# Two-batch attention products on the two halves of TensorE's rows, with q and k tables of half the size

## The chip, the cores and the metric

The kernel runs on one core of a Trainium2 chip. The metric is the device time of one execution in microseconds (us). Before the change the median of three runs was 1541.83 us (1538.89 to 1542.16).

## What is computed

The reference is a transformer block in fp32 on x of shape (8, 512, 128): attention with a relative bias, a mixture of experts, causal attention without that bias, and the mixture again. The change is in the attention alone, which is used twice (attention "a" with the bias, attention "m" with a plain causal mask):

```python
q, k, v = x @ Wq.T + bq, x @ Wk.T + bk, x @ Wv.T + bv     # 16 heads of 8 columns
sim  = einsum('bhid,bhjd->bhij', q, k)                    # 512 x 512 per head and batch
sim  = sim + transpose(rel_emb[rp_bucket], (2, 0, 1)) * SCALE
attn = softmax(sim + causal, axis=-1)
out  = einsum('bhij,bhjd->bhid', attn, v) @ Wo.T + bo     # x = x + out
```

## The kernel before

**Terms and rows.** q and k have to be multiplied in more than bf16 precision. Each is split into three bf16 parts, and six products of parts ("terms") of 8 rows each are stacked on the contraction axis of TensorE: 48 rows. `qs[par]` and `ks[par]` hold these rows for one batch, [128, 16 heads, 512], twice (`par` is the batch's parity). Three more rows of q (from `MROW`) carry the negated row maximum in three bf16 parts, against ones in k. Twelve more (`CORNER`) mask the corners of the diagonal blocks. The remaining rows are zero on one side and cost nothing but room.

**Row products and column products.** For each head the scores are made twice. The row products (`rows`, L680) put queries on the partitions of three PSUM banks, four matmuls of 512, 384, 128 and 256 columns. VectorE (DVE) adds the bias and takes the row maximum (L930). The column products (`cols`, L694) put keys on the partitions of three other banks, four matmuls of the same widths, with the maximum already subtracted by the three extra rows. TensorE then adds the bias or mask into the same banks (L268: 16 matmuls on 32 columns of the array each in attention a; L313: four 128x128 matmuls in attention m). ScalarE (ACT) takes the exponential into `prob` (L806, three instructions a head). Each bank exists once, so a head's product waits until the head before it has been read: `exp_done` from ACT for columns, `row_read` from DVE for rows.

**The order.** `step(b)` on every engine works on the column side of batch b and the row side of batch b+1, head by head; steps run from -2 to 8. Step -2 makes the tables of batch 0. Step -1 has row products only, step 7 column products only, steps 0 to 6 have both. After the head's products a table `SLOTS` places small uses of one shared bank: projections of x, transposes, the output projection. `values` (L712, 16 fp32 matmuls on 32 columns of the array each, four heads at once) follows heads 4, 8, 12 and the next step's head 0.

**The way of q and k.** ACT rounds q and k to parts (L859), POOL or DVE makes the rests. SP stores each part to DRAM (L485, 6 stores a batch), then per half of the heads clears the maximum rows (L453) and loads the stack: three DMAs for q (two of them broadcast one stored part to three or two terms) and three for k (L448), so that a half takes seven DMAs with the clearing one. The maximum goes from ACT to DRAM (L834) and from there to its rows in q (L458), once for heads 0 to 7, once for heads 8 to 15. The SP queue is in order: stores, clears, loads, maxima and, in attention a, the expert weights (L464, L473) follow each other. At the start of an attention DVE fills `ks[0]`, `qs[0]` and `ks[1]` (L1052, L1053, L1014) and POOL `qs[1]` (L566), SP loads the corner rows (L204), and in attention a it stores the bias vectors (L181) and spreads them (L191).

## Time and profile before

| | us |
|---|---|
| median of three runs | 1541.83 |
| the profiled execution | 1543.84 |
| its span on the core | 1542.1 |
| TensorE busy | 1180.5 (77%) |
| VectorE busy | 1029.4 (67%) |
| ScalarE busy | 832.2 (54%) |

The profiled execution lies 2.0 us over the median, and its span is 1.7 us shorter than its own time. The matmul's busy time is a modelled one and overlaps. Attention a takes about the span's first 485 us, attention m the stretch from about 750 to 1225 us; the two mixtures of experts take the rest.

### The profile page before, as it was taken

Reading aid. Unit: us, or ns where it says so; the run is one execution under the profiler, and the core shown is the slowest. Engines: PE = TensorE matmul, PEld = TensorE weight load, DVE = VectorE, ACT = ScalarE, POOL = GpSimd, SP = SyncE. Lnnn points to the kernel's source line nnn. Section 1 sums busy time; section 2 is a strip of 40 time slices with the busy share of each in tenths; the row PEclk is TensorE's granted clock in tenths of the full one; section 3 lists DMA queues with packets and bytes.
Section 4 is the critical chain, followed back from the end, with each engine's and each line's share of the span. In section 5 each row is a group of like instructions: output and inputs, shape, how many; then the busy total and the mean of one; then the engine's idle time right before and its main releaser. Section 6 shows DMA issues by size and latency. Waiting matters only on the chain. (4 is left out here: it accounts for less than half of the span.)

```text
span 1542.1 us, 28070 instructions
## 1 busy us (share of the span) xinstructions
PE 1180.5 (77%) x9712; PEld 765.8 (50%) x9830; DVE 1029.4 (67%) x3397; ACT 832.2 (54%) x1644; POOL 686.7 (45%) x791
## 2 busy tenths in 40 slices
PE   1269999999984789997325789999998526999970
PEld 0124555555443567886212445555555325887850
DVE  5577887788722945765366878788884174776772
ACT  2116766666562766775111556776766325776740
POOL 4113554554213446771256544344421227773276
PEclk9969999999996898999756999999999757999985
DMA  4733344443202206998234133322220035888222
GB/s 99 118 58 87 93 125 125 112 131 110 53 30 80 78 22 163 257 219 185 70 83 98 41 69 79 75 65 62 63 58 24 21 137 124 249 247 208 76 78 73
DMA packets 107498, 159.88 MB, mean 104 GB/s; under 512 B 22358, under 2 KB 77206, under 8 KB 104086
## 3 DMA queue, kind: packets, MB, share of 16 engines
q1 hardware_dynamic: 96220, 136.81, 32.1%
q0 software_dynamic: 9984, 20.47, 7.5%
q8 instruction: 79, 1.29, 0.4%
q10 hardware_dynamic: 1152, 0.79, 0.3%
q14 instruction: 63, 0.52, 0.1%
HBM read 111.82 MB, written 46.19 MB: 102 GB/s over the span
## 5 line engine op out<-in xcount | busy, mean ns | idle before, releaser
L930 DVE CUSTOM_DVE_ANT_0 a_row_ps<-a_row_ps,a_rowbias 128x512 f32<-128x512 f32 (+3 forms) x512 | 234.7, 525 | 74.9 <-PE a_row_ps L680 44.5
L930 DVE CUSTOM_DVE_ANT_0 m_row_ps<-m_row_ps,m_rowmask 128x512 f32<-128x512 f32 (+3 forms) x512 | 233.9, 526 | 57.8 <-PE m_row_ps L680 31.0
L806 ACT ACTIVATE a_prob<-a_col_ps 128x512 f32<-128x512 f32 (+1 forms) x384 | 174.4, 528 | 84.7 <-PE a_col_ps L268 82.6
L806 ACT ACTIVATE m_prob<-m_col_ps 128x512 f32<-128x512 f32 (+1 forms) x384 | 174.3, 527 | 75.6 <-PE m_col_ps L313 74.1
L680 PE MATMUL m_row_ps<-m_ks,m_qs 128*128 128x384 bf16 (+3 forms) x496 | 112.0, 320 | 56.7 <-DVE m_rowmax L930 28.4
L680 PE MATMUL a_row_ps<-a_ks,a_qs 128*128 128x384 bf16 (+3 forms) x492 | 104.4, 320 | 56.8 <-DVE a_rowmax L930 28.8
L1586 DVE TENSOR_TENSOR f_hl<-f_hid,f_hh 128x512 fp32r<-128x512 f32 x124 | 92.3, 769 | 66.1 <-ACT f_hh L1434 64.5
L1236 POOL DMA_INDIRECT f_xg<-x_rows,f_index x92 | 100.6, 1094 | 62.1 <-PE f_turn_ps L1321 31.3
L1236 POOL DMA_INDIRECT g_xg<-x_rows,g_index x92 | 98.8, 1074 | 42.2 <-issue 23.5
L1586 DVE TENSOR_TENSOR g_hl<-g_hid,g_hh 128x512 fp32r<-128x512 f32 x124 | 83.9, 695 | 45.7 <-ACT g_hh L1434 43.5
L694 PE MATMUL m_col_ps<-m_qs,m_ks 128*128 128x384 bf16 (+3 forms) x481 | 95.1, 303 | 20.5 <-DMA m_qs<-maxima 9.1
L694 PE MATMUL a_col_ps<-a_qs,a_ks 128*128 128x384 bf16 (+3 forms) x461 | 87.9, 298 | 19.3 <-DMA a_qs<-maxima 9.7
L680 PEld LDWEIGHTS m_row_ps<-m_ks,m_qs 128*128 128x128 bf16 x512 | 43.9, 101 | 111.2 <-DVE m_rowmax L930 69.4
L680 PEld LDWEIGHTS a_row_ps<-a_ks,a_qs 128*128 128x128 bf16 x512 | 41.4, 99 | 109.5 <-DVE a_rowmax L930 54.0
L651 POOL DMA_INDIRECT m_yg<-y_rows,slotu x64 | 63.6, 993 | 64.5 <-POOLq L85 46.2
L1251 POOL DMA_INDIRECT g_yg<-y_rows,slotu x64 | 62.8, 981 | 65.3 <-DMA y_rows<-g_yrow 46.1
L712 PE MATMUL a_out_ps<-a_prob,a_vaug 128*32 128x512 f32 (+3 forms) x1024 | 78.8, 450 | 1.3 <-ACT a_prob L806 1.3
L712 PE MATMUL m_out_ps<-m_prob,m_vaug 128*32 128x512 f32 (+3 forms) x1024 | 77.2, 443 | 1.3 <-ACT m_prob L806 1.3
L694 PEld LDWEIGHTS m_col_ps<-m_qs,m_ks 128*128 128x128 bf16 x512 | 44.8, 100 | 66.2 <-ACT m_prob L806 31.8
L694 PEld LDWEIGHTS a_col_ps<-a_qs,a_ks 128*128 128x128 bf16 x512 | 45.4, 100 | 58.8 <-ACT a_prob L806 22.4
L930 DVE DVE_READ_ACCUMULATOR2_ANT m_rowmax<- 128x1 f32 x512 | 73.5, 143 | 0.0
L930 DVE DVE_READ_ACCUMULATOR2_ANT a_rowmax<- 128x1 f32 x512 | 73.3, 143 | 0.0
(380 smaller groups left out, 2931.8 us busy)
## 6 DMA issues: line engine op xcount, KB each, us to landing
f_w<-w_halves SPq DMA_DIRECT2D x46, 512.0 KB
g_w<-w_halves SPq DMA_DIRECT2D x46, 512.0 KB, 5.1
w_halves<-a_pair SPq DMA_DIRECT2D x18, 512.0 KB, 3.4
qk_parts<-a_qkp SPq DMA_DIRECT2D x48, 128.0 KB, 2.2
qk_parts<-m_qkp SPq DMA_DIRECT2D x48, 128.0 KB
y_rows<-f_yrow SPq DMA_DIRECT2D x23, 256.0 KB, 4.9
y_rows<-g_yrow SPq DMA_DIRECT2D x23, 256.0 KB, 5.6
a_pair<-in_whole SPq DMA_DIRECT2D x18, 256.0 KB, 2.7
```

What stands on the lines that cost most here:

```text
L651: nc.gpsimd.indirect_dma_start(out=yg[:, n % YG, r, k, :], out_offset=None, in_=yrows, in_offset=bass.IndirectOffsetOnAxis(ap=slotu[:, at: ...
L680: ins = nc.tensor.matmul(row_ps[i][:, col:col + width], qs[par][:, h, P * blk:P * (blk + 1)], ks[par][:, h, 0:width], start=True, stop=True)
L694: nc.tensor.matmul(col_ps[i][:, col:col + width], ks[par][:, h, P * blk:P * (blk + 1)], qs[par][:, h, P * blk:P * blk + width], start=(n = ...
L712: ins = nc.tensor.matmul(out_ps[32 * t:32 * (t + 1), q0:SEQ], vaug[par][:, j, h, :], prob[PBUF[h]][:, pcol:pcol + SEQ - q0], start=(j == 0 ...
L806: nc.scalar.activation(prob[PBUF[h]][:, SEQ * i:SEQ * i + width], col_ps[i][:, 0:width], ACT.Exp).then_inc(s["exp_done"], 1)
L930: ins = nc.vector.tensor_tensor_reduce(row_ps[i][:, col:col + width], row_ps[i][:, col:col + width], bias, 1.0, MASK, ALU.add, ALU.max, ro ...
L1236: nc.gpsimd.indirect_dma_start(out=xg[i % 3][:, k, :], out_offset=None, in_=gate.rows, in_offset=bass.IndirectOffsetOnAxis(ap=index[:, n:n ...
L1251: nc.gpsimd.indirect_dma_start(out=yg[b % 3][:, r, k, :], out_offset=None, in_=yrows, in_offset=bass.IndirectOffsetOnAxis(ap=slotu[:, n:n ...
L1586: nc.vector.tensor_tensor(hl[i % 2][:, k, :], hid[k][:], hh[i % 2][:, k, :].bitcast(F32), ALU.subtract).then_inc(s["h_split"], 1)
```

## The change

There is now one `qs` and one `ks`, and each batch has 64 of their 128 rows: even batches rows 0 to 63, odd ones rows 64 to 127. 48 term rows, 3 maximum rows and 12 corner rows make 63. A matmul then contracts over 64 rows. `cols` and `rows` have become one function, `products`, which issues a column matmul of batch b on one half of the rows, then the row matmul of the same width of batch b+1 on the other half, four such pairs, and the bias or mask of the head's columns only after all of them. The stack of terms is written out in DRAM by 12 stores a batch in place of 6, and a half of it is loaded by one DMA for q and one for k in place of three and three. The second tables are gone with their fills; the corners of both halves are loaded in step -2, behind the DMA that makes the DRAM zeros. The freed room takes an eighth `prob` buffer (the waits for one are every fourth head) and two more buffers for gathered expert rows (`YG`).

```diff
-QRUNS = [(0, 0, 3), (1, 0, 2), (2, 0, 1)]
-KRUNS = [(0, 1, 3), (0, 1, 2), (0, 0, 1)]
-HALF_DMAS = len(QRUNS + KRUNS) + 1
-MROW = 96
+QPARTS = [0, 0, 0, 1, 1, 2]
+KPARTS = [0, 1, 2, 0, 1, 0]
+TERMS = len(QPARTS)
+ROWG = P // 2
+HALF_DMAS = 3
+MROW = TERMS * HD
...
-NPB = 7
-YG = 6
+NPB = 8
+YG = 8
...
+            def store_parts(m, par, which, part):
+
+                sp.wait_ge(s[f"part_{'qk'[which]}"], m * 3 + part + 1)
+                for t, used in enumerate((QPARTS, KPARTS)[which]):
+                    if used == part:
+                        sp.dma_start(scratch[par, which, t].rearrange("d h n -> h d n"),
+                                     qkp[which][:, part]).then_inc(s[f"{'qk'[which]}_written"], 16)
...
+                for which, dst in enumerate((qs, ks)):
+
+                    sp.wait_ge(s[f"{'qk'[which]}_written"], (m + 1) * 16 * TERMS)
+                    of = scratch[par, which, :, :, heads, :].rearrange("t d h n -> (t d) (h n)")
+                    sp.dma_start(dst[ROWG * par:ROWG * par + TERMS * HD, heads, :], of).then_inc(s[f"half{half}_loaded{par}"], 16)
...
+            def products(b, h):
+
+                par = b % 2
+                mine, other = slice(ROWG * par, ROWG * (par + 1)), slice(ROWG * (1 - par), ROWG * (2 - par))
...
+                for i in range(3):
+
+                    for x, ((cblk, col, width), (rblk, rcol, rwidth)) in enumerate(zip(COLBANKS[i], ROWBANKS[i])):
+                        if has_cols:
+                            if x == 0 and not (b == 0 and h == 0):
+                                pe.wait_ge(s["exp_done"], b * (3 * H) + 3 * (h - 1) + i + 1)
+                            nc.tensor.matmul(col_ps[i][:, col:col + width], ks[mine, h, P * cblk:P * (cblk + 1)],
+                                             qs[mine, h, P * cblk:P * cblk + width], start=(x == 0), stop=False,
+                                             skip_group_check=True)
+                        if has_rows:
+                            if x == 0 and not (n == 0 and h == 0):
+                                pe.wait_ge(s["row_read"], n * (3 * H) + 3 * (h - 1) + i + 1)
+                            ins = nc.tensor.matmul(row_ps[i][:, rcol:rcol + rwidth], qs[other, h, P * rblk:P * (rblk + 1)],
+                                                   ks[other, h, 0:rwidth], start=True, stop=True)
+                            if x == len(ROWBANKS[i]) - 1:
+                                ins.then_inc(s["row_full"], 1)
+                if has_cols:
+                    for i, held in enumerate(COLBANKS):
+                        for blk, col, width in held:
+                            ins = tables.add_bias(col_ps[i], col, h, width)
+                        ins.then_inc(s["col_full"], 1)
...
-                nc.vector.memset(ks[1][:].bitcast(F32), TWO_ONES).then_inc(s["k_set"], 1)
```

TensorE in attention a, the products of one head in a step that has both sides, before. `a_col_ps` are the column banks, `a_row_ps` the row banks, and a row of 32 is a matmul of the bias:

```order
L694 MATMUL a_col_ps<-a_qs,a_ks 128x512 [waits a_exp_done]
L694 MATMUL a_col_ps<-a_qs,a_ks 128x384 [waits a_exp_done]
L694 MATMUL a_col_ps<-a_qs,a_ks 128x128
L694 MATMUL a_col_ps<-a_qs,a_ks 128x256 [waits a_exp_done]
L268 MATMUL a_col_ps<-a_keybias,a_stack 32x144 x8
L268 MATMUL a_col_ps<-a_keybias,a_stack 32x128
L268 MATMUL a_col_ps<-a_keybias,a_stack 32x96
L268 MATMUL a_col_ps<-a_keybias,a_stack 32x64
L268 MATMUL a_col_ps<-a_keybias,a_stack 32x32
L268 MATMUL a_col_ps<-a_keybias,a_stack 32x144 x4
L680 MATMUL a_row_ps<-a_ks,a_qs 128x512 [waits a_row_read]
L680 MATMUL a_row_ps<-a_ks,a_qs 128x384 [waits a_row_read]
```

The same head now:

```order
L687 MATMUL a_col_ps<-a_qs,a_ks 128x512 [waits a_exp_done]
L693 MATMUL a_row_ps<-a_ks,a_qs 128x512 [waits a_row_read]
L687 MATMUL a_col_ps<-a_qs,a_ks 128x384 [waits a_exp_done]
L693 MATMUL a_row_ps<-a_ks,a_qs 128x384 [waits a_row_read]
L687 MATMUL a_col_ps<-a_qs,a_ks 128x128
L693 MATMUL a_row_ps<-a_ks,a_qs 128x128
L687 MATMUL a_col_ps<-a_qs,a_ks 128x256 [waits a_exp_done]
L693 MATMUL a_row_ps<-a_ks,a_qs 128x256 [waits a_row_read]
L268 MATMUL a_col_ps<-a_keybias,a_stack 32x144 x8
```

The row products stand between the column products, and the bias of head h stands behind the wait for VectorE's last read of head h-1.

SP, one half of the heads, before: the clearing DMA, the three loads of q, the three of k and the maximum.

```order
L453 DMA a_qs<-zeros 3x4096 [waits a_col_full]
L448 DMA a_qs<-qk_parts 24x1x4096 [waits a_q_written]
L448 DMA a_qs<-qk_parts 16x1x4096
L448 DMA a_qs<-qk_parts 8x4096
L448 DMA a_ks<-qk_parts 24x4096 [waits a_k_written]
L448 DMA a_ks<-qk_parts 16x4096
L448 DMA a_ks<-qk_parts 8x4096
L458 DMA a_qs<-maxima 3x4096 [waits a_m_stored]
```

The same half now, with the last stores ahead of it:

```order
L440 DMA qk_parts<-a_qkp 16x8x512 [waits a_part_q]
L440 DMA qk_parts<-a_qkp 16x8x512 [waits a_part_k]
L457 DMA a_qs<-zeros 3x4096 [waits a_col_full]
L450 DMA a_qs<-qk_parts 48x4096 [waits a_q_written]
L450 DMA a_ks<-qk_parts 48x4096 [waits a_k_written]
L462 DMA a_qs<-maxima 3x4096 [waits a_m_stored]
```

The broadcasting loads of 24 and 16 rows are gone; q and k each come in one load of 48 rows.

## Rows read from the trace of the kernel before

**Rows 1.** The page's 40 slices: busy tenths of two engines, and TensorE's granted clock.

```profile
PE   1269999999984789997325789999998526999970
DVE  5577887788722945765366878788884174776772
PEclk9969999999996898999756999999999757999985
```

**Rows 2.** Stretches: us, busy us by engine (instructions), granted clock, DMA share, GB/s.

```profile
197.40:243.90 46.50, 43.88 (x570) 24.96 (x578) 37.28 (x166) 31.41 (x67) 24.36 (x32) 1.00 0.43 118
...
431.80:467.00 35.20, 29.16 (x450) 16.14 (x449) 5.83 (x26) 24.31 (x52) 5.57 (x10) 1.00 0.06 18
...
950.60:995.80 45.20, 42.29 (x382) 24.67 (x386) 37.18 (x169) 31.29 (x67) 18.87 (x26) 1.00 0.29 69
```

**Rows 3.** VectorE's timeline, one step of attention a: start, us, engine, line.

```profile
260.13 0.70 DVE L930 CUSTOM_DVE_ANT_0 a_row_ps<-a_row_ps,a_rowbias 128x512 f32<-128x512 f32 x1 [1.54 <-remote]
...
261.89 0.87 DVE L903 BATCH_NORM_STATS2 a_gstats<-resid 128x6 f32<-128x128 f32 x4
...
283.83 0.70 DVE L930 CUSTOM_DVE_ANT_0 a_row_ps<-a_row_ps,a_rowbias 128x512 f32<-128x512 f32 x1 [2.57 <-PE a_row_ps L680]
```

**Rows 4.** TensorE's timeline from head 4's bias to head 5's, attention a.

```profile
254.94 0.42 PE L268 MATMUL a_col_ps<-a_keybias,a_stack 128*32 128x144 bf16 x16
...
255.93 2.36 PE L712 MATMUL a_out_ps<-a_prob,a_vaug 128*32 128x512 f32 x32
...
258.72 0.71 PE L694 MATMUL a_col_ps<-a_qs,a_ks 128*128 128x512 bf16 x4
259.35 0.42 PE L268 MATMUL a_col_ps<-a_keybias,a_stack 128*32 128x144 bf16 x16
```

**Rows 5.** TensorE's timeline, one head of attention m.

```profile
1010.21 0.71 PE L694 MATMUL m_col_ps<-m_qs,m_ks 128*128 128x512 bf16 x4
1010.75 0.39 PE L313 MATMUL m_col_ps<-m_keymask,identb 128*128 128x128 bf16 x4
```

**Rows 6.** TensorE's timeline, attention a: one head's bias and the products behind it.

```profile
266.49 0.42 PE L268 MATMUL a_col_ps<-a_keybias,a_stack 128*32 128x144 bf16 x16
266.84 0.72 PE L680 MATMUL a_row_ps<-a_ks,a_qs 128*128 128x512 bf16 x4
```

**Rows 7.** ScalarE's timeline in step 7 of attention a and of attention m.

```profile
450.61 1.36 ACT L806 ACTIVATE a_prob<-a_col_ps 128x512 f32<-128x512 f32 x3 [0.57 <-PE a_col_ps L268]
...
1192.33 1.36 ACT L806 ACTIVATE m_prob<-m_col_ps 128x512 f32<-128x512 f32 x3 [0.43 <-PE m_col_ps L313]
```

**Rows 8.** SP's timeline: issues of the first half's loads in attention m.

```profile
786.56 1.99 SPq L448 DMA_DIRECT2D m_qs<-qk_parts  x3
788.59 1.09 SPq L448 DMA_DIRECT2D m_ks<-qk_parts  x3
```

**Rows 9.** TensorE's first row product there, with the idle time ahead.

```profile
802.69 0.84 PE L680 MATMUL m_row_ps<-m_ks,m_qs 128*128 128x384 bf16 x3 [26.38 <-DMA m_ks<-qk_parts]
```

**Rows 10.** Waits in total, attention m from 797 to 850 us: us, times, longest.

```profile
PE m_col_ps L694 <- DMA m_qs<-maxima: 9.1, 1, 9.1
```

**Rows 11.** A stretch at the start of attention m, columns as in rows 2.

```profile
806.00:814.00 8.00, 5.35 (x18) 2.36 (x18) 6.11 (x26) 3.13 (x5) 2.00 (x2) 0.73 0.12 40
```

**Rows 12.** SP in attention a: the bias is spread at the start; the maximum in step 6.

```profile
52.32 0.82 SPq L191 DMA_DIRECT2D a_rowbias<-bias_vectors  x2
...
402.85 0.25 SPq L458 DMA_DIRECT2D a_qs<-maxima  x1
```

**Rows 13.** TensorE in attention a behind a maximum, before step 0 and in step 6.

```profile
103.58 1.22 PE L694 MATMUL a_col_ps<-a_qs,a_ks 128*128 128x512 bf16 x4 [8.14 <-DMA a_qs<-maxima]
...
404.95 1.25 PE L694 MATMUL a_col_ps<-a_qs,a_ks 128*128 128x512 bf16 x4 [1.61 <-DMA a_qs<-maxima]
```

**Rows 14.** VectorE: the first maximum of attention a; the normalising ahead of m's.

```profile
61.88 0.70 DVE L930 CUSTOM_DVE_ANT_0 a_row_ps<-a_row_ps,a_rowbias 128x512 f32<-128x512 f32 x1 [11.81 <-DMA a_rowbias<-bias_vectors]
...
796.04 1.34 DVE L895 TENSOR_SCALAR m_xn<-resid,m_meanvar,m_rstd 128x128 f32<-128x128 f32 x4 [1.50 <-POOL m_rstd L592]
```

More of the change, by code:

```diff
@@ L666, in _ @@
             pe.wait_ge(s["w_loaded"], 128)
-            def rows(n, par, h):
-                if isinstance(n, int) and n < 2 and h == 0:
-                    tables.corners_loaded(pe, par)
-                if h % HH == 0:
-                    pe.wait_ge(s[f"half{h // HH}_loaded{par}"], (n - par) * (HALF_DMAS * 8) + HALF_DMAS * 16)
-                for i, held in enumerate(ROWBANKS):
-                    if not (isinstance(n, int) and n == 0 and h == 0):
-                        pe.wait_ge(s["row_read"], n * (3 * H) + 3 * (h - 1) + i + 1)
-                    for blk, col, width in held:
-                        ins = nc.tensor.matmul(row_ps[i][:, col:col + width], qs[par][:, h, P * blk:P * (blk + 1)],
-                                               ks[par][:, h, 0:width], start=True, stop=True)
-                    ins.then_inc(s["row_full"], 1)
```

92 lines of the change are left out of this document (34 added, 58 removed).

## The prediction

> **What bounds the kernel now.** I read the 40 slices first [rows 1]. In the two attentions (slices 4 to 12 and 23 to 31) TensorE shows 9 in nearly every slice, mostly at a clock of 9, with VectorE at 7 or 8. So the question is what a step costs there, and how much of it is TensorE's. The stretches give that [rows 2]. A full step of attention a takes 46.5 us with TensorE busy 43.9, VectorE 37.3 and ScalarE 31.4, at the full clock of 2.4 GHz. A full step of attention m takes 45.2 us with 42.3, 37.2 and 31.3.
>
> Both TensorE and VectorE are limits, in turn. VectorE idles 46.5 - 37.3 = 9.2 us in a step. 1.54 and 2.57 us of that stand in front of the first maximum behind two of the four `values` [rows 3], and the other two are alike. During `values` TensorE does nothing that feeds VectorE. In the other twelve head-to-head intervals VectorE is almost without a gap. A head's four maxima take 1.76 us (260.13 to 261.89) [rows 3]. 37.3 us less four of these groups in the `values` intervals is 30.3 us of work, and the twelve intervals take 46.5 - 4 x 4.4 = 28.9 us together: VectorE's work fills them, and a little spills over. Nothing done to TensorE can shorten these by much. The four intervals with `values` are TensorE's.
>
> **The `values` interval.** From head 4's bias at 254.94 to head 5's at 259.35 are 4.41 us [rows 4]. The bias with the row products behind it takes 0.99 (to 255.93), `values` with the transposes 2.79 (to 258.72), the column products 0.63 (to 259.35). The bias alone takes 0.35 [rows 6], which leaves 0.64 for the row products.
>
> The pair. No row of this trace shows two matmuls on different rows of the array. The nearest are the bias matmuls, four at a time on different columns: 16 of them have 12 x 144 + 128 + 96 + 64 + 32 = 2048 columns, which at 2.4 columns a ns would be 0.85 us one by one. They take 0.35 [rows 6], so such parts of the array do run beside each other. The bounds for a head's row products are nothing (they lie wholly beside the column products) and 0.53 us (1280 columns one by one). I take nothing, since the bias rows are the nearest.
>
> The change of tiles. Four column products take 0.63 us up to the bias on 32 columns [rows 4], and 0.54 up to a mask on 128 columns in m [rows 5]. So a change between kinds of tiles costs 0.09 us. In attention a their number falls by one in a `values` interval: bias and `values` are both on 32 columns and now follow each other. In attention m the mask is a full 128x128 matmul and the pairs are not, so each head pays two changes that it doesn't pay now.
>
> Attention a: bias 0.26 + `values` and transposes 2.79 + pairs 0.63 = 3.68 against 4.41, a gain of 0.73, four times a step: 2.9 us. Attention m, `values` and transposes taken as in a: mask 0.21 (four times 128 columns) + change 0.09 + 2.79 + pairs 0.54 + change 0.09 = 3.72, against 0.21 + 0.54 + change 0.09 + 2.79 + 0.54 = 4.17. That is 0.45, four times: 1.8 us.
>
> Trainium skill, TensorEngine Tiling (Array Packing), Key Properties: changing the tiling mode drains TensorE. By that rule, the trace agrees with 0.09 us, the change costs attention m two drains a head. Trainium skill, TensorE: Matmul & The Clock Gate, Measured speedup vs the span model: four row tiles together gave 3.07 times the speed of one, not 4. An estimate from that page is a pair that takes 1.3 times one product in place of 1.0; it would take 0.16 us from each `values` interval, and the sum would be some 9 us smaller.
>
> **The new coupling.** A head's last row product waits for VectorE's last read of the head before. Pairs put it in front of the bias, and so in front of ScalarE. ScalarE's own loop is 1.36 + 0.57 = 1.93 us a head in a and 1.36 + 0.43 = 1.79 in m when nothing else stands in it [rows 7]; VectorE's is 1.76. The next head's first pair is free some 0.57 + 0.5 us after VectorE's last read (pair to exponential, then the first of three exponentials), earlier than VectorE comes to it. I followed the twelve VectorE-bound intervals head by head, asking at each which of ScalarE's last exponential, VectorE's last read and TensorE comes last: some heads get 0.3 us longer, where ScalarE has a copy in hand, some shorter, and the sum stays. I take 0, with bounds of a 1.5 us gain and a 1.5 us loss a step. In step 7 there are no rows. In a it stays as it is (35.2 us [rows 2]); in m each turn of ScalarE's loop has one change more, 16 x 0.09 = 1.5 us lost.
>
> **Full steps.** Attention a: steps 1 to 5, 5 x 2.9 = 14.5; step 0 has three `values`, 2.2; step 6 2.9. Attention m: 5 x 1.8 = 9.0, step 0 1.4, step 6 1.8, step 7 -1.5. Together 30.3 us.
>
> **The loads.** At the start of m the first half of q and k is issued from 786.56 to 789.68 [rows 8], and TensorE starts on it at 802.69 [rows 9], 13 us behind the issue. From 806 to 814 us, with the second half still on its way, the DMA share is 0.12, two engines of sixteen [rows 11]: a few work off a long tail while the others rest. I hold the broadcasting loads of 24 and 16 rows for its cause, because q's three take 1.99 us to issue against 1.09 for k's three [rows 8]. The change removes them. VectorE would then come last: it normalises until 797.4 [rows 14], behind a fill of `ks[1]` that goes and gathered rows that stay; I take 0.9 us less for it. So the first maximum comes at 796.5 in place of 803.0 (0.35 behind TensorE): 6.5 us.
>
> The first maximum load of m keeps TensorE waiting for 9.1 us [rows 10], that of a for 8.14 [rows 13]. The same load lands in 2.1 us where no tail stands before it (402.85 to 404.95) [rows 12, 13]. With the tail gone that is 7.0 us in m and 6.0 in a, and 1.2 more in each because the first row product now stands beside the first column product and not behind the head's bias: 8.2 and 7.2.
>
> Start of a: the spreading of the bias begins at 52.32 [rows 12] when its vectors are stored, and releases VectorE at 61.88 [rows 14]. Ahead of that store stand four load DMAs less, but also two corner loads and six part stores more (1.15 MB). I take a gain of 3 us for the tail, with bounds of -2 and +6. In step 6 of a the maximum comes 1.6 us late [rows 13], since SP stood behind a weight store that lay behind the tail; I take 2.5 us, with what VectorE loses there. Together 6.5 + 8.2 + 7.2 + 3 + 2.5 = 27.4 us.
>
> **What costs nothing.** Six more stores a batch and eight loads less leave SP about as much to issue (0.4 to 0.7 us each [rows 8]), and a load has most of half a step before its use. POOL's fill of `qs[1]` and the new `prob` and gather buffers stand on no path. The clock: in step 7 TensorE was busy 29.2 of 35.2 us at 1.00 [rows 2], and the new steps keep it as busy.
>
> **The sum.** 1543.8 - 30.3 - 27.4 = 1486.1 for the profiled execution, and 2.0 less for the median of the runs: 1484 us. Its own range is 1460 to 1506, from the coupling (14 steps x 1.5 = 21 us) and the start.
>
> **Rivals.**
> - *No overlap.* If two matmuls on different rows go one by one, a `values` interval is 3.68 + 0.53 = 4.21 in a and 4.25 in m, near what they are, and only the loads pay: 1541.8 - 27.4 + 4 for the coupling = 1518. For it: no row shows row tiles. Against: the bias [rows 6]. 13%.
> - *Slower.* If each change from one half of the rows to the other costs as much as a change of tiles, a head pays seven more, 0.63 us, and overlaps nothing. TensorE needs 42 + 16 x 0.63 = 52 us where a step takes 46, some 6.5 us more in each of 14 steps: 1541.8 + 91 - 27.4 = 1605. It decides from 27.4 / 14 = 2 us a step, 0.12 us a head. 6%.
> - *VectorE without a gap.* If pairs feed VectorE through `values` too, a step falls to some 38.8 us, 4.5 below my 43.4: 1484 - 14 x 4.5 = 1421. Against: its three banks hold 1.76 us of work, and `values` with the transposes takes 2.79 [rows 4]. 8%.
> - *The tail stays.* If the late loads come from what is queued in all, more stores make it no better: 1484 + 25 = 1509. 11%.
> - My forecast: 62%.
>
> Faster by over 0.2% (3 us, about what a measurement can tell from no change) 0.91, within it 0.03, slower 0.06. The range of 8 in 10 leaves out the slower rival and VectorE without a gap: 1440 to 1520.
>
> **What would show it.** Right: a full step of about 43.5 us in both attentions; the two matmuls of a pair starting within some 10 ns; waits for the first maximum of about 2 us; no stretch with a DMA share of 0.12 there. Wrong: pairs of 1.1 us up to the bias (no overlap); steps that stay at 46 us with ScalarE waiting behind VectorE's reads (the coupling); a granted clock under 1.00 in the steps.

## The result: 1516.67 us, and the profile after

The changed kernel takes 1516.67 us in the median (1512.77 to 1517.35, four runs) against 1541.99 for the kernel before in the same rounds: a ratio of 0.984, 95% interval 0.9821 to 0.9859. That is 25 us faster where 58 were forecast. The profiled execution took 1517.33 us, its span is 1515.6. In later rounds the same kernel had a median of 1518.92 and a ratio of 0.9864 (0.9831 to 0.9896). Two of the six runs of one experiment below, `e3_rows7`, fell into a slower state of the chip (1526.97 and 1531.94 us), and its row in the table goes by the other four.

The page's 40 slices after the change, which answer to [rows 1]:

```profile
PE   1388998999884879998237788988998427999970
DVE  4497888888614847755379778888872175776772
PEclk9999999999986989999655799999998658999985
```

VectorE shows more 8s in attention a. TensorE now has 8s where it had 9s, and its clock is low for longer at the start of attention m (slices 20 to 23 are 6, 5, 5 and 7, before it was 7, 5 and 6 in slices 20 to 22) and around its end (slices 31 to 34 are 8, 6, 5 and 8, before it was 7, 5 and 7 in slices 32 to 34).

Stretches of the changed kernel. A line has its length in us, the busy us of TensorE, of its weight loads, of VectorE, ScalarE and GpSimd (instructions in brackets), the granted clock as a share of 2.4 GHz, the DMA share and GB/s. They are two full steps of attention a that follow each other, step 7 of a, a full step of m, step 7 of m. The first, second and fourth answer to [rows 2].

```profile
228.10:273.20 45.10, 40.88 (x578) 21.52 (x578) 37.62 (x167) 31.18 (x67) 24.32 (x32) 0.96 0.54 146
273.20:316.90 43.70, 39.42 (x580) 20.59 (x580) 37.55 (x167) 31.27 (x67) 24.34 (x32) 1.00 0.55 144
...
407.80:449.20 41.40, 36.11 (x476) 18.14 (x464) 5.78 (x24) 25.71 (x55) 6.49 (x11) 0.88 0.05 16
...
959.50:1003.30 43.80, 39.11 (x386) 20.13 (x387) 37.36 (x167) 31.16 (x67) 18.79 (x27) 1.00 0.39 89
...
1141.10:1182.80 41.70, 36.08 (x294) 17.34 (x292) 5.86 (x24) 25.76 (x55) 6.66 (x11) 0.88 0.05 15
```

A full step at a granted clock of 1.00 takes 43.7 us in a (43.6 forecast) and 43.8 in m (43.4 forecast). The other full step of a does the same work and takes 45.1 at a mean clock of 0.96. Step 7 takes 41.4 and 41.7 us, at 0.88. Now longer stretches, cut from first exponential to first exponential, and step 7 to its last. In the kernel before: steps 1 to 5, 6 and 7 of a, then the same of m.

```profile
150.30:383.10 232.80, 219.72 (x2853) 124.80 (x2891) 186.57 (x833) 157.26 (x330) 119.29 (x155) 1.00 0.42 115
383.10:431.80 48.70, 44.67 (x568) 24.62 (x576) 35.91 (x160) 26.29 (x56) 12.03 (x17) 0.93 0.24 69
431.80:469.00 37.20, 29.91 (x468) 16.49 (x466) 6.25 (x27) 25.73 (x55) 6.97 (x12) 1.00 0.06 17
...
904.40:1131.20 226.80, 212.21 (x1903) 123.47 (x1931) 187.80 (x838) 156.42 (x331) 92.74 (x127) 1.00 0.28 67
1131.20:1174.10 42.90, 40.47 (x372) 23.10 (x375) 35.37 (x159) 26.29 (x56) 6.87 (x12) 1.00 0.14 34
1174.10:1210.10 36.00, 29.73 (x290) 16.61 (x292) 6.57 (x28) 25.70 (x55) 7.31 (x12) 0.99 0.05 17
```

In the changed kernel, steps 1 to 5 and 6 of a, then the same of m (its steps 7 stand above):

```profile
141.00:363.60 222.60, 201.32 (x2898) 105.69 (x2890) 187.76 (x831) 156.02 (x330) 118.29 (x154) 0.98 0.53 138
363.60:407.80 44.20, 39.01 (x576) 20.26 (x568) 35.13 (x158) 26.04 (x57) 12.47 (x18) 0.92 0.28 74
...
871.20:1097.50 226.30, 202.47 (x1933) 104.24 (x1931) 189.06 (x839) 155.99 (x331) 94.25 (x130) 0.97 0.38 86
1097.50:1141.10 43.60, 39.42 (x375) 19.67 (x374) 34.92 (x158) 26.05 (x57) 6.58 (x11) 0.92 0.14 29
```

| us (mean granted clock) | before | after | new loads alone | after, with fillers |
|---|---|---|---|---|
| a, steps 1 to 5 | 232.8 (1.00) | 222.6 (0.98) | 232.7 (1.00) | 221.4 (1.00) |
| a, step 6 | 48.7 (0.93) | 44.2 (0.92) | 45.4 (1.00) | 41.5 (1.00) |
| a, step 7 | 37.2 (1.00) | 41.4 (0.88) | 39.6 (0.91) | 39.4 (1.00) |
| m, step 0 | 56.7 (0.89) | 55.9 (0.74) | 56.4 (0.92) | 59.1 (0.73) |
| m, steps 1 to 5 | 226.8 (1.00) | 226.3 (0.97) | 226.4 (1.00) | 223.8 (0.98) |
| m, step 6 | 42.9 (1.00) | 43.6 (0.92) | 42.9 (1.00) | 41.4 (1.00) |
| m, step 7 | 36.0 (0.99) | 41.7 (0.88) | 36.0 (1.00) | 39.2 (1.00) |

The last two columns are experiments from below (`e1_loads`, `e8_fill5`). Five full steps of a gained 10.2 us of the 14.5 forecast, five of m 0.5 of 9.0, and the two steps 7 lost 4.2 + 5.7 = 9.9 where 1.5 was forecast. These three together gained 0.8 us. The two steps 0 gained 2.1 + 0.8; step 6 gained 4.5 in a, much of it through the loads (the new loads alone gain 3.3), and lost 0.7 in m, where 1.8 was forecast. So the products' side gained a few us over a whole execution, of the 30.3 forecast.

**The pairs overlap fully.** TensorE's timeline of the changed kernel around `values` (start, us; it answers to [rows 4]; L687 is the column product, L693 the row product):

```profile
241.50 0.42 PE L268 MATMUL a_col_ps<-a_keybias,a_stack 128*32 128x144 bf16 x16
241.73 2.34 PE L713 MATMUL a_out_ps<-a_prob,a_vaug 128*32 128x512 f32 x32
...
244.59 0.39 PE L687 MATMUL a_col_ps<-a_qs,a_ks 64*128 64x512 bf16 x1
244.59 0.39 PE L693 MATMUL a_row_ps<-a_ks,a_qs 64*128 64x512 bf16 x1
...
245.23 0.42 PE L268 MATMUL a_col_ps<-a_keybias,a_stack 128*32 128x144 bf16 x16
```

The two matmuls of a pair start together, and four pairs take 0.64 us (244.59 to 245.23), as four single column products did (0.63 [rows 4]). The interval from bias to bias is 3.73 us, forecast 3.68. In m it is 3.86 (994.25 to 998.11), forecast 3.72 [rows 5]:

```profile
994.25 0.40 PE L313 MATMUL m_col_ps<-m_keymask,identb 128*128 128x128 bf16 x4
...
998.11 0.40 PE L313 MATMUL m_col_ps<-m_keymask,identb 128*128 128x128 bf16 x4
```

Trainium skill, TensorE: Matmul & The Clock Gate, Measured speedup vs the span model: four row tiles ran 3.07 times as fast as one, a quarter less than four. Here two row tiles of 128 columns lose nothing, 0.64 against 0.63 us.

**The loads.** TensorE's first row product and its first column product in m, VectorE's first maximum in a (the row product answers to [rows 9], the maximum to [rows 14]), and TensorE behind the maximum in step 6 of a [rows 13]:

```profile
774.82 1.25 PE L693 MATMUL m_row_ps<-m_ks,m_qs 64*128 64x512 bf16 x4 [18.48 <-DMA m_ks<-qk_parts]
...
813.82 0.58 PE L687 MATMUL m_col_ps<-m_qs,m_ks 64*128 64x512 bf16 x1 [2.84 <-issue]
```

```profile
61.38 0.70 DVE L929 CUSTOM_DVE_ANT_0 a_row_ps<-a_row_ps,a_rowbias 128x512 f32<-128x512 f32 x1 [18.07 <-DMA a_rowbias<-bias_vectors]
```

```profile
383.14 0.61 PE L687 MATMUL a_col_ps<-a_qs,a_ks 64*128 64x512 bf16 x1 [1.97 <-DMA a_qs<-maxima]
```

From the issue of m's first load of q (766.98) to its first row product are 7.8 us, where they were 16.1 (786.56 to 802.69). From the end of a (469.0 before, 449.2 after) to m's first maximum it is 326.4 us in place of 334.0. The wait of 8.14 us for the first maximum in a [rows 13] is gone. In m, in front of the first column product, 2.84 us are left of 9.1 [rows 10]; the view names no releaser for them, but the maximum's load was issued at 811.29, 2.53 us ahead of that product, so this is the wait of about 2 us that was forecast. From the first maximum to the first exponential it is 36.5 us in a and 39.7 in m, in place of 43.2 and 44.7: 6.7 and 5.0 us gained, forecast 7.2 and 8.2. The first maximum of a comes 0.5 us earlier, not 3, and the wait for the maximum in step 6 of a is still there (1.97 us, forecast gone).

**The clock.** TensorE and then VectorE of the changed kernel near the start of a step, at head 3, with two stretches:

```profile
236.55 0.39 PE L693 MATMUL a_row_ps<-a_ks,a_qs 64*128 64x512 bf16 x1 [0.73 <-DVE a_rowmax L929]
...
237.31 0.33 PE L693 MATMUL a_row_ps<-a_ks,a_qs 64*128 64x384 bf16 x1 [0.38 <-DVE a_rowmax L929]
...
238.51 2.08 PE L767 MATMUL a_work_ps<-a_wo,a_ctxT 128*128 128x128 f32 x8
```

```profile
240.62 0.69 DVE L993 TENSOR_TENSOR resid<-a_work_ps,resid 128x512 f32<-128x512 f32 x1 [1.19 <-PE a_work_ps L767]
```

```profile
234.40:237.80 3.40, 2.30 (x30) 1.06 (x28) 3.37 (x18) 1.84 (x4) 2.91 (x8) 1.00 0.91 180
237.80:241.20 3.40, 3.40 (x29) 2.45 (x30) 2.21 (x9) 1.36 (x3) 3.30 (x5) 0.50 0.31 110
```

TensorE waits twice for VectorE's last read, is busy 2.30 of 3.40 us, and much of that with products on 64 rows. Then the granted clock is 0.50, which is 1.2 GHz in place of 2.4. The output projection takes 2.08 us (1.16 at the full clock, 370.97 in step 6), and VectorE waits 1.19 for it. In steps 1 to 5 of a three such falls stand behind head 3 (149.1, 237.8 and 326.6), and exactly the three steps with one take 45.1 us; the two without take 43.6. A second trace of the same kernel, `after_again`, has them at the same places (150.0, 238.7 and 327.5). Before, steps 1 to 5 of a had none. In step 7 the clock falls beside `values` of heads 8 and 12, whose intervals are 4.79 and 6.07 us in place of 3.63.

Trainium skill, TensorE: Matmul & The Clock Gate, A second HAM failure mode: psum-queue depth-cycling: where TensorE idles briefly and often between groups of matmuls, as it goes round its PSUM banks, its clock can go to and fro between the two levels. The rows above agree: the waits are for banks that VectorE or ScalarE still reads. Such waits are not all of it: below, `e2_halves` has falls with TensorE busy 248.5 of 253.2 us.

### The profile page after: what moved, and what is told of

Read it like the earlier page. It is cut to its first block and busy times, and to the rows that moved or that the text cites. A ratio compares the mean times of both kernels' runs of the same rounds, so it can differ in the third digit from the quotient of the medians.

```text
span 1515.6 us, 28093 instructions
## 1 busy us (share of the span) xinstructions
PE 1162.1 (77%) x9830; PEld 714.2 (47%) x9830; DVE 1021.2 (67%) x3395; ACT 828.9 (55%) x1644; POOL 680.7 (45%) x789
## 5 line engine op out<-in xcount | busy, mean ns | idle before, releaser
L693 PE MATMUL a_row_ps<-a_ks,a_qs 64*128 64x512 bf16 (+3 forms) x512 | 126.7, 332 | 53.9 <-DVE a_rowmax L929 29.1
L693 PE MATMUL m_row_ps<-m_ks,m_qs 64*128 64x512 bf16 (+3 forms) x512 | 129.7, 338 | 44.7 <-DVE m_rowmax L929 25.9
L687 PE MATMUL m_col_ps<-m_qs,m_ks 64*128 64x512 bf16 (+3 forms) x512 | 119.0, 317 | 27.9 <-ACT m_prob L805 18.2
L687 PE MATMUL a_col_ps<-a_qs,a_ks 64*128 64x512 bf16 (+3 forms) x512 | 116.1, 314 | 22.7 <-ACT a_prob L805 15.4
L713 PE MATMUL m_out_ps<-m_prob,m_vaug 128*32 128x512 f32 (+3 forms) x1024 | 87.2, 487 | 1.3 <-ACT m_prob L805 1.3
L693 PEld LDWEIGHTS a_row_ps<-a_ks,a_qs 64*128 64x128 bf16 x512 | 39.7, 97 | 95.0 <-DVE a_rowmax L929 65.4
L693 PEld LDWEIGHTS m_row_ps<-m_ks,m_qs 64*128 64x128 bf16 x512 | 40.2, 98 | 88.9 <-DVE m_rowmax L929 65.7
L687 PEld LDWEIGHTS m_col_ps<-m_qs,m_ks 64*128 64x128 bf16 x512 | 39.5, 96 | 87.9 <-ACT m_prob L805 58.6
L687 PEld LDWEIGHTS a_col_ps<-a_qs,a_ks 64*128 64x128 bf16 x512 | 39.7, 95 | 80.6 <-ACT a_prob L805 50.9
L1450 ACT ACTIVATE f_hid<-f_hid_ps,f_bias 128x512 f32<-128x512 f32 x92 | 59.7, 690 | 23.6 <-DMA f_bias<-in_bias 17.8
```

Of the source, the lines that this page charges most:

```text
L687: nc.tensor.matmul(col_ps[i][:, col:col + width], ks[mine, h, P * cblk:P * (cblk + 1)], qs[mine, h, P * cblk:P * cblk + width], start=(x = ...
L693: ins = nc.tensor.matmul(row_ps[i][:, rcol:rcol + rwidth], qs[other, h, P * rblk:P * (rblk + 1)], ks[other, h, 0:rwidth], start=True, stop ...
L713: ins = nc.tensor.matmul(out_ps[32 * t:32 * (t + 1), q0:SEQ], vaug[par][:, j, h, :], prob[h % NPB][:, pcol:pcol + SEQ - q0], start=(j == 0 ...
L1450: nc.scalar.activation(hid[k][:], hid_ps[k][:], ACT.Gelu, bias=bias_of(i)[:, k:k + 1]).then_inc(s["gelu_done"], 1)
```

## The experiments

All ran five rounds against the kernel before. Theory: loads and overlap are worth what was forecast, and the rest went because the granted clock falls, which the half-filled products allow. Rivals: the coupling of ScalarE to VectorE, the loads, the gathers of GpSimd.

| run | median us | ratio to before | 95% interval |
|---|---|---|---|
| e1_loads | 1516.52 | 0.9824 | 0.9791 to 0.9857 |
| e3_rows7 (four runs) | 1515.64 | 0.9786 | 0.9740 to 0.9833 |
| e4_fill | 1513.02 | 0.9832 | 0.9793 to 0.9871 |
| e2_serial | 1570.71 | 1.0184 | 1.0151 to 1.0217 |
| e2_halves | 1594.02 | 1.0340 | 1.0303 to 1.0377 |
| e5_serial128 | 1536.17 | 0.9965 | 0.9944 to 0.9986 |
| e6_fill3 | 1516.46 | 0.9846 | 0.9823 to 0.9870 |
| e7_both | 1509.68 | 0.9797 | 0.9774 to 0.9820 |
| after_again | 1518.92 | 0.9864 | 0.9831 to 0.9896 |
| e8_fill5 | 1499.51 | 0.9742 | 0.9703 to 0.9780 |
| e9_fill64 | 1503.09 | 0.9762 | 0.9719 to 0.9804 |
| e8_again | 1505.33 | 0.9741 | 0.9719 to 0.9763 |
| e10_room | 1503.10 | 0.9722 | 0.9697 to 0.9747 |
| e11_gather | 1498.56 | 0.9697 | 0.9675 to 0.9719 |

Runs of one kernel spread by up to 20 us, so a difference of medians below some 5 us is settled by the stretches of the traces or not at all. A trace shows one execution, which can lie well off the median of its kernel: that of `e1_loads` is its slowest (1525.9), that of `e5_serial128` its fastest (1531.35).

### The loads alone

The kernel before, with the twelve stores a batch and the one load for q and one for k, and nothing else of the change. Its diff, cut:

```diff
-HALF_DMAS = len(QRUNS + KRUNS) + 1
...
+HALF_DMAS = 3
...
-                    for first, stride, count in runs:
...
+                    of = scratch[par, which, :, :, heads, :].rearrange("t d h n -> (t d) (h n)")
+                    sp.dma_start(dst[0:TERMS * HD, heads, :], of).then_inc(s[f"half{half}_loaded{par}"], 16)
...
+                            for t, used in enumerate((QPARTS, KPARTS)[which]):
+                                if used == part:
+                                    sp.dma_start(scratch[par, which, t].rearrange("d h n -> h d n"),
+                                                 qkp[which][:, part]).then_inc(s[f"{'qk'[which]}_written"], 16)
```

> The kernel before with one part of the change alone: the stack of 48 rows is written to DRAM by twelve stores and read by one transfer for q and one for k in each half. Its two tables of 128 rows, the order of the products and of the bias stay. Theory (the loads are worth about what was forecast, the missing gain lies in the full steps and step 7): full steps stay at 46.5 us in a and 45.2 in m, step -1 falls from 44.1 to about 36 in a and from 45.4 to about 39 in m, and the time is 1515 (the forecast's 27.4 us of loads) to 1523 (the 19 us that the step by step difference of the two traces puts on the loads). Rival (the loads give little, and what the changed kernel gained came from the products): 1532 to 1540.

Steps 1 to 5 of a, step 7 of a, steps 1 to 5 of m:

```profile
143.10:375.80 232.70, 219.66 (x2850) 124.95 (x2891) 186.42 (x833) 157.21 (x331) 119.33 (x155) 1.00 0.51 133
421.20:460.80 39.60, 32.54 (x472) 17.58 (x468) 6.36 (x27) 25.68 (x55) 6.94 (x12) 0.91 0.05 16
...
887.50:1113.90 226.40, 211.71 (x1902) 123.25 (x1930) 188.26 (x843) 156.37 (x330) 92.75 (x127) 1.00 0.38 85
```

The loads alone are 1543.00 - 1516.52 = 26.5 us, forecast 27.4, and the full steps are as before. In medians this is as much as the whole change brings, so everything that the change does to the products comes out near zero, within some 5 us. The traces put less on the loads: the span of this slowest execution is 17.9 us shorter than before's (1542.1 to 1524.2), and from step 0 to step 7 of both attentions it takes 723.8 us where the changed kernel takes 718.8 and the kernel before 726.3. Its step 7 of a has a fall as well (0.91, 39.6 us in place of 37.2), with 128 rows in every product.

### Half the rows, and the order

Three kernels part the two. `e2_halves` is the changed kernel in the old order; `e2_serial` is the changed kernel with four column products, four row products, then the bias; `e5_serial128` is `e1_loads` with that same order, and 128 rows.

| | order of a head's products | rows of a product |
|---|---|---|
| changed kernel | four column/row pairs, bias | 64 |
| e2_serial | four columns, four rows, bias | 64 |
| e5_serial128 | four columns, four rows, bias | 128 |
| e2_halves | four columns, bias, four rows | 64 |
| e1_loads | four columns, bias, four rows | 128 |

> The changed kernel with another order inside a head: all four column products, then all four row products, then the bias. The tables of 64 rows, the loads and the row products in front of the bias stay; only the alternation of the two halves of TensorE's rows goes. Theory (the pairs overlap fully in the changed kernel, 0.65 us from the first pair to the bias): the distance to the bias grows to about 1.2 us, each of the four intervals with the products of values by 0.5 to 0.6 us and a full step by 2 to 6 us, TensorE has no idle time that lets the clock fall (11 us back), and the time is 1530 to 1575. Rival (the halves do not overlap in the changed kernel, which would explain its 1517, near the 1518 worked out for that): within 3 us of the changed kernel.

> The changed kernel in the order of the kernel before: column products, bias, then row products of a head. Against the kernel before with only the new loads (1516.5) the difference is that every product fills 64 of TensorE's rows instead of 128, with the same columns, order and waits. Theory (half filled rows are what lets the granted clock fall; order and waits are not needed for it): full steps without a fall stay at 46.5 in a and 45.2 in m, several others are 1 to 3 us longer behind a stretch at 1.2 GHz, step 7 is longer by 3 to 5 us in each attention, and the time is 1530 to 1565. Rival (the clock falls because of the new order and its waits, as the row products in front of the bias couple ScalarE to VectorE): 1514 to 1520, with a granted clock of 1.00 in the full steps.

> The kernel before with the new loads and one change of order: the row products of a head stand in front of its bias. It is the order of the run with four column products, four row products and then the bias (1570.7), but with 128 rows in every product. Theory (the 54 us between that run and the new loads alone are half filled rows and the clock, not the coupling of ScalarE to VectorE): full steps at 46.5 to 47.5 in a and 45.2 to 46.5 in m, all at a granted clock of 1.00, and 1514 to 1530. Rival (the coupling costs, whatever the rows): 1545 to 1570.

Steps 1 to 5 of a and of m in `e2_halves`, `e2_serial` and `e5_serial128`:

```profile
145.40:398.60 253.20, 248.49 (x2894) 126.82 (x2890) 187.11 (x832) 157.86 (x331) 117.39 (x154) 0.93 0.48 124
...
919.40:1174.60 255.20, 249.99 (x1933) 125.52 (x1930) 188.58 (x837) 157.87 (x330) 93.00 (x127) 0.92 0.33 75
```

```profile
145.40:382.20 236.80, 223.57 (x2898) 116.65 (x2890) 188.43 (x831) 156.31 (x330) 118.05 (x154) 0.95 0.50 130
...
901.90:1143.60 241.70, 225.70 (x1933) 114.40 (x1930) 189.47 (x837) 156.26 (x331) 93.78 (x129) 0.94 0.36 80
```

```profile
145.90:382.10 236.20, 220.58 (x2861) 124.33 (x2894) 188.73 (x831) 156.39 (x331) 117.89 (x154) 1.00 0.50 132
...
889.40:1121.50 232.10, 214.32 (x1902) 122.97 (x1931) 190.16 (x839) 156.78 (x330) 93.94 (x130) 1.00 0.37 84
```

With 128 rows the clock is 1.00 in these steps in either order; with 64 rows one after the other it is 0.92 to 0.95 in either order, where `e2_serial` had been expected to lose its falls. So products on half of the rows let it fall in the full steps, and the old order is not safe from it (in step 7 a fall came with 128 rows too). What goes with them is not parted here: a product fills half of the rows, and the two halves of the rows take turns. Of the other things in which the kernels differ, the buffers are worth nothing by `e10_room` below, and the single tables were not tested apart. In time, `e2_halves` has the order and the waits of `e1_loads` and is 1594.0 against 1516.5, slower than either theory had expected (1530 to 1565). It isn't the clock alone. The one full step of a that is nearly without a fall in `e2_halves` (145.4 to 193.3, a granted clock of 0.99) takes 47.9 us against 46.5 in `e1_loads`, 1.4 more for the same columns; an estimate from it, for 7 full steps in each attention, is some 20 us of the 77. Also, pairs that do not overlap are dear in themselves: `e2_serial` is 52 to 54 us slower than the changed kernel, and its TensorE is busy 22 us more in steps 1 to 5 of a. That refutes the rival of no overlap by time as well.

The coupling is not free: at a clock of 1.00, `e5_serial128` has 236.2 and 232.1 us where `e1_loads` has 232.7 and 226.4. That is 0.7 us a step in a and 1.1 in m, within the forecast's bound of 1.5, but not the 0 taken. It is more than the coupling alone, since here the row products, one after the other, also delay the bias, which pairs do not. Its 1536.2 lies outside both expectations (1514 to 1530, and 1545 to 1570). In the changed kernel no such price is seen: its steps at the full clock are 43.6 to 43.8 us, where the forecast had them.

### Fillers: step 7, and the wrong heads

A filler is a matmul whose result nobody uses, put in to keep TensorE at work. `e3_rows7` pairs the column products of step 7 with row products that nobody reads. `e4_fill` adds in heads 7 and 15 two matmuls whose results are overwritten. Both diffs are cut:

```diff
 # e3_rows7
+                        if n == NB:
...
+                            nc.tensor.matmul(row_ps[i][:, rcol:rcol + rwidth], qs[other, h, P * rblk:P * (rblk + 1)], ...)
 # e4_fill
+                            if x == 0 and i < 2 and h in (7, 15) and has_rows:
+                                nc.tensor.matmul(col_ps[i][:, 0:width], qs[:, h, 0:P], qs[:, h, 0:width], ...)
```

> The changed kernel, with row products of nobody in step 7 too: the four column products of a head are again paired with four in the other 64 rows, whose results nobody reads. This adds 128 matmuls and takes nothing away. Theory (the granted clock falls in step 7 because its products fill only half of TensorE's rows): the intervals of heads 8 and 12 in step 7 go back from 4.79 and 6.07 us in a, and 5.27 and 6.36 in m, to about 3.7 each, with a granted clock of 1.00 there, and the time falls by 5 to 8 us to 1509 to 1512. Rival (step 7 is longer because of the order or the waits, and the clock only shows it): 1517 or up to 3 us more, with the same intervals.

> The changed kernel, with two matmuls more in heads 7 and 15 of each full step (512 and 384 columns over 128 rows, into the column banks that the next product overwrites), 0.37 us in all, at places where TensorE waited 0.73 and 0.38 us for VectorE's last read. Theory (the longer full steps are those in which the granted clock fell after these waits, and TensorE's idle time is what lets it fall): the fall at the end of every second or third full step is gone, full steps of 45.1 in a and 45.2 to 47.4 in m become 43.7 and 43.9, and the time falls by 6 to 11 us to 1506 to 1511. Rival (the order costs it: row products in front of the bias make ScalarE wait for VectorE, whatever the clock does): the added matmuls change nothing or cost their time, 1517 to 1521.

Step 7 of a, steps 1 to 5 of m and step 7 of m in `e3_rows7`:

```profile
408.00:447.00 39.00, 33.59 (x540) 17.26 (x528) 5.48 (x23) 25.72 (x55) 6.28 (x10) 0.96 0.06 17
...
870.00:1104.40 234.40, 209.38 (x1937) 106.56 (x1936) 189.07 (x839) 156.08 (x331) 93.73 (x129) 0.94 0.37 84
1148.40:1187.20 38.80, 33.10 (x354) 16.60 (x352) 5.46 (x23) 25.73 (x55) 6.34 (x10) 0.95 0.05 16
```

Step 7 is shorter by 2.4 and 2.9 us with its clock at 0.96 and 0.95: the interval of head 8 is back at 3.68, that of head 12 only at 5.15 in a. But this execution had more falls in steps 1 to 5 of m (234.4 us, where the changed kernel took 226.3, and 228.4 in `after_again`), and there the two kernels are the same. So where falls come can differ between executions, and one trace of a step says little about a kernel that is near a fall. In time the run decides nothing: 1515.6 lies between the two expectations.

`e4_fill` put its matmuls in the wrong heads. I had read the wait at 236.55 as head 15's; it is head 3's of the next step. The fall behind it stayed, with the same wait of 0.73 us at 237.66, and 1513.0 us lies between the two expectations. They did something elsewhere, though. Step 6 of a in `e4_fill`, to be held against the 44.20 us at 0.92 above:

```profile
365.00:406.00 41.00, 36.85 (x574) 19.39 (x568) 35.34 (x159) 26.01 (x56) 12.66 (x19) 1.00 0.29 82
```

That of m takes 41.2 us at 1.00, in place of 43.6 at 0.92. The fillers stand in these steps too, and the falls of both are gone.

### Fillers where TensorE waits

> The changed kernel, with the same two extra matmuls (512 and 384 columns over 128 rows, results overwritten) in heads 3 and 11 of each full step in place of heads 7 and 15. In the trace of the changed kernel TensorE waits for VectorE's reads there: 0.73 and 0.38 us in head 3, 0.29 and 0.38 in head 11; heads 7 and 15 of the last try had next to no such wait, and the falls behind head 3 stayed. Theory (TensorE's idle time in head 3, with products that are half filled, lets the clock fall): no fall behind head 3 in a, full steps of a all at 43.6 to 43.9, fewer falls in m, and 1500 to 1511. Rival (idle time has no part in it): falls as before, 1513 to 1521.

> The changed kernel with both fillers: the extra matmuls in heads 3 and 11 of full steps, and row products of nobody beside the column products of step 7. Theory: the gains add, the full steps at 43.7 and 43.9, step 7 shorter by 2 to 4 us in each attention, 1493 to 1505. Rival (falls only move to another place when one is filled): 1510 to 1518.

In heads 3 and 11 alone they give 1516.5, a miss, inside the rival's 1513 to 1521. The falls behind head 3 in steps 1 to 5 of a are gone, as expected, but two others stand at the ends of steps 1 and 2 (186.8 and 231.2): these five steps keep a mean clock of 0.98 and those of m of 0.97, as in the changed kernel. With step 7 filled too it is 1509.7, just under the rival's 1510 to 1518; of the falls left there, four began behind heads 14 and 15 (228.3, 320.4, 958.7 and 1047.5), others at 183.9 and 296.5 and in steps 6 and 7. The rival, that falls move to the next thin place, had this right. The next runs cover heads 3, 7, 11, 14 and 15 in every step with column products, and step 7; `e9_fill64` reads 64 rows in the extra matmuls in those heads. The first diff is against `e7_both`, the second against `e8_fill5`:

```diff
 # e8_fill5
-                            if x == 0 and i < 2 and h in (3, 11) and has_rows:
+                            if x == 0 and i < 2 and h in (3, 7, 11, 14, 15):
 # e9_fill64
-                                nc.tensor.matmul(col_ps[i][:, 0:width], qs[:, h, 0:P], qs[:, h, 0:width], ...)
+                                nc.tensor.matmul(col_ps[i][:, 0:width], qs[mine, h, 0:P], qs[mine, h, 0:width], ...)
```

> The changed kernel itself once more, beside the next two in the same rounds. Both theories: 1512 to 1519.

> The changed kernel with row products of nobody in step 7 and with the two extra matmuls over 128 rows (512 and 384 columns) in heads 3, 7, 11, 14 and 15 of every step that has column products. In the run with heads 3 and 11 the falls that were left began behind heads 14 and 15 (228.3, 320.4, 958.7, 1047.5) and in step 7. Theory (what TensorE does in such a stretch decides the clock): those are gone, at most one fall for three full steps is left, and the time is 1497 to 1508. Rival (falls move to another place, and five fillers of 0.37 us a step cost up to 1.9 us where TensorE is behind): 1510 to 1525.

> The same, but the extra matmuls in those five heads read only the 64 rows of the running batch instead of all 128: the same number of instructions, columns and engine time, half of TensorE's rows. Theory, if it is the filled rows that count, as the two orders with 128 and 64 rows suggest: more falls than with 128 rows, 3 to 10 us slower than that run, 1503 to 1515. Rival (only TensorE's idle time counts): the same time as with 128 rows within 2 us, and the same number of falls.

Steps 1 to 5 and step 7 of a, the same of m, in `e8_fill5`; then steps 1 to 5 of both in `e9_fill64`:

```profile
140.00:361.40 221.40, 202.23 (x2928) 105.89 (x2941) 188.08 (x831) 156.20 (x330) 118.45 (x154) 1.00 0.53 139
402.90:442.30 39.40, 33.11 (x542) 17.37 (x534) 5.20 (x21) 25.69 (x55) 6.56 (x10) 1.00 0.05 16
...
863.80:1087.60 223.80, 202.15 (x1966) 104.70 (x1986) 189.65 (x839) 156.06 (x331) 93.85 (x129) 0.98 0.39 87
1129.00:1168.20 39.20, 32.68 (x361) 17.15 (x362) 5.46 (x23) 25.69 (x55) 6.70 (x11) 1.00 0.05 16
```

```profile
143.90:367.00 223.10, 204.91 (x2950) 106.11 (x2944) 187.72 (x831) 156.10 (x331) 117.42 (x153) 0.98 0.53 138
...
871.50:1094.00 222.50, 202.87 (x1983) 102.66 (x1981) 189.56 (x839) 156.02 (x330) 93.68 (x129) 0.99 0.39 89
```

1499.5 against 1518.9 for the changed kernel in the same rounds, with work added and none taken away, and 1505.3 in the rounds after. Steps 1 to 7 of a ran at 1.00 throughout. Not all of the 19 us is seen where the fillers are. The two spans in the table differ by 18.7 us (1515.6 to 1496.9), of which 11 lie between step 0 and step 7 of the two attentions; the rest lies in the mixtures of experts, where the kernels are the same and where the last stretch, from the end of m on, takes 328.7 us here and 333.7 in `e8_again`, the same kernel. So the clock is shown for some 11 us, net of what the fillers cost, and the rest is not placed. Nor is the clock all that makes a step long: the third step of a takes 45.5 us in `e8_fill5` and 45.3 in `e8_again`, both at 1.00, against 43.6 in the changed kernel. Why is open. Whether a filler needs 128 rows is not settled: with 64 rows there is a fall here and there that the other lacks (0.98 in a, 0.99 in m), but the medians differ by 3.6 us and the intervals overlap. The fillers show that what TensorE does in such a stretch counts, the two orders that the rows of its products count. How the two weigh was not measured.

### Step 0 of m, and the room

Step 0 of m gained nothing in any of these. GpSimd's timeline of the changed kernel there, ScalarE's longest wait there, and GpSimd in `e11_gather`, where four of the eight gathers stand in front of the split of x:

```profile
831.56 1.27 POOL L641 TENSOR_TENSOR m_xl<-m_xnT,m_xh 128x512 fp32r<-128x512 f32 x1 [5.20 <-ACT m_xnT L822]
833.00 1.11 POOL L652 DMA_INDIRECT m_yg<-y_rows,slotu  x1 [0.16 <-issue]
...
842.85 1.18 POOL L564 TENSOR_TENSOR m_rest<-m_qk,m_qkp 128x512 f32<-128x512 f32 x1
```

```profile
ACT m_qkp L858 <- POOL m_rest L564: 6.1, 1, 6.1
```

```profile
821.07 1.11 POOL L654 DMA_INDIRECT m_yg<-y_rows,slotu  x1 [0.17 <-issue]
...
832.69 1.17 POOL L566 TENSOR_TENSOR m_rest<-m_qk,m_qkp 128x512 f32<-128x512 f32 x1
```

Both next kernels stand on `e8_fill5`, and `e10_room` has the order of buffers of the kernel before as well. The diffs are cut:

```diff
 # e11_gather
+                    if like == 0:
+                        gather_rows(5, 0, 1)
                     if like >= 0:
                         low_of_x(m, number_of(like, base, "turn_x", 0))
...
-                        gather_rows(5, 0, 2)
+                        gather_rows(5, 1, 2)
 # e10_room
-NPB = 8
-YG = 8
+NPB = 7
+YG = 6
```

> The changed kernel with the fillers in heads 3, 7, 11, 14, 15 and in step 7 once more, beside the next two in the same rounds: 1495 to 1505 by both theories.

> The same with the room that the change freed given back: seven probability buffers in place of eight and six buffers for gathered rows in place of eight. Theory (as forecast, the buffers are worth nothing by themselves; the gain is loads, the pairs and the clock): within 3 us of the kernel with eight. Rival (a part of the gain is the eighth buffer, as ScalarE waited for the product of values before it could fill the next buffer): 5 to 20 us slower, with longer steps at head 7 or 8.

> The same kernel with four of the eight gathers of batch 5's rows issued in front of the split of x in step 0 of m, where GpSimd stood idle for 5.20 us, in place of behind it. In step 0 of m of the changed kernel ScalarE waits 6.1 us for m_rest, which GpSimd makes behind the eight gathers (4.7 us in the kernel before). Theory (step 0 of m is set by GpSimd's gathers and not by the products, so it could give nothing of the 1.8 us forecast for it): the interval of head 7 in step 0 of m falls from 9.07 by 4 to 5 us, step 0 from 59 to 54 to 55, and the time by 3 to 5 us. Rival (step 0 is long through the 28 us at 1.2 GHz in it): within 1 us of the kernel without this.

The interval of head 7 falls from 9.09 us (`e8_again`) to 3.93, step 0 of m from 56.8 to 52.6, with 25 us of it still at 1.2 GHz, and the time from 1505.3 to 1498.6. So GpSimd's gathers held this step up by some 4 us, at about the same clock (0.77 and 0.76). At a ratio of 0.9697 it is the fastest of all: 46.5 us faster than the kernel before in the same rounds, where the change alone brought 25. The room that the change freed is worth nothing that these runs can tell: 1503.1 without it against 1505.3.

## Why the prediction was right and wrong

It had the sign and the range right and the size wrong: 25 us of 57.8.

- **The loads: right in sum by the medians** (26.5 alone, 27.4 forecast), while the trace of that run shows 17.9. By term, in the changed kernel: start of m 7.6 of 6.5 forecast, the first maxima 6.7 and 5.0 of 7.2 and 8.2, and the start of a 0.5 of 3. In step 6 of a the wait stays (1.97 us, 1.13 with the new loads alone), though with these the step is 3.3 us shorter, of 2.5 forecast. The rival of a tail that stays is refuted: the first load of m has landed in time for a product 7.8 us behind its issue, in place of 16.1.
- **The pair: right.** Row products cost nothing beside column products; the `values` interval is 3.73 us in a (3.68) and 3.86 in m (3.72). Full steps at the full clock are 43.7 and 43.8 (43.6 and 43.4). An estimate from these two is that 14 of the 14.5 and 7 of the 9.0 us forecast for steps 1 to 5 would be there at the full clock; with the fillers it was 11 in a (221.4 us). VectorE without a gap did not come, and of the slower rival, dear changes between the halves of the rows, nothing shows in the pairs.
- **The step that failed is in "What costs nothing": "The clock: in step 7 TensorE was busy 29.2 of 35.2 us at 1.00 [rows 2], and the new steps keep it as busy."** Busy time was the wrong thing to carry over. Step 7 before was busy with products on 128 rows. The new one has the same products on 64, and the full steps have both fewer busy microseconds (39.4 in place of 43.9) and half-filled ones. The clock fell, for some 10 us in steps 1 to 5 of a and 14 in those of m, 7 in each step 6 and 10 in each step 7. A fall in a full step of a took back 1.4 us, 4 in all; steps 1 to 5 of m would take 219 us at 43.8 each and took 226.3. Step 6 of m is 2.4 us longer than in `e4_fill`, where it runs at 1.00; step 6 of a is 3.2 us longer than there, but it had a fall before the change too (0.93). The steps 7 are 4.2 and 5.7 us longer than before; at a clock of 1.00 they are still 1.0 and 1.9 longer in `e9_fill64` (38.2 and 37.9), and 2.2 and 3.2 in `e8_fill5`, so the clock has 2 to 3 and 2.5 to 4 us of it. Together, without step 6 of a, that is some 20 us. Fillers, which cost time themselves, brought back 19 us of the median, 11 of them in the attentions.
- **Where the forecast and the traces part.** The span fell by 26.5 us where 57.7 were forecast. Of the 31 missing, 13 lie in the steps 1 to 5, 8 in the steps 7, 3 in the steps 6, 5 net at the starts of the two attentions, and the rest in the steps 0 and the last mixture.
- **A second term was mis-sized: step 0 of m** (1.4 us forecast, 0.8 measured). It waits for GpSimd's gathers, which do not come earlier when TensorE does. I had taken its gain from the full steps without reading its own waits. Its clock is lower than before as well (0.74, before 0.89).
- **The coupling** was taken as 0. With products one after the other it is at most 0.7 and 1.1 us a step, within the bounds, and the full-clock steps of the changed kernel show none of it.
- The total lies near the 1518 of the rival without overlap, and that rival is false. Its sum was "the loads alone", and by luck of the numbers the clock took about what the pairs gave. The total could not tell them apart; the timeline and `e2_serial` did.

## What to carry over

When a change lets TensorE work less in the same time, or fills fewer of its rows, ask what that does to its clock before booking the gain: look for stretches that are thinly filled in the new order, and read the granted clock behind them. Where TensorE waits anyway, a matmul that nobody reads can be worth more than it costs (19 us of the median here, 11 of them placed by the traces). A part of a change that is worth measuring alone should be built alone: here the loads, some twenty lines, gave as much as the whole change.

## What was not expected of the hardware

- Products on 64 rows that do not overlap make a step dearer even at nearly the full clock (0.99): 47.9 us against 46.5 with the same order, columns and waits. The cause was not looked into.
- Some falls of one kernel come in other places from execution to execution, others do not. Step 0 of a had none in `e8_fill5` (41.7 us) and one in `e8_again` (46.0 us), the same kernel; the fall is not the whole difference, since `e10_room` took 44.1 us without one. The three falls behind head 3 stood at the same places in both traces of the changed kernel.
- Two matmuls on different halves of the rows, each with all 128 columns, run at twice the speed of one: four pairs in 0.64 us, four single products in 0.63.
